# Who writes the source number into the scattered rows: a graph network's edge sort on one Trainium2 core

## The chip, the cores and the metric

The kernel runs on one core of a Trainium2 chip (trn2). The metric is the device time of one execution in microseconds; lower is better. An engine is named by its job (TensorE, VectorE, ScalarE, GpSimd, SyncE) or, in code and rows, as PE, DVE, ACT, POOL, SP.

## The reference, cut to what matters

Four graph layers on 3125 nodes of 256 features, each ahead of a residual sum. The change touches only what is computed for the first, and the order of the edges that the others read:

```
edge_index = stack([src, dst])            # 50000 edges, sorted by dst
h = maximum(layernorm(x), 0)
h = (h * node_vec1) @ L0_weight
x = x + relu(segment_sum(edge_weight[:, None] * h[edge_col], edge_row, 3125) + L0_bias)
                                          # edge_row = src, edge_col = dst
... three more layers, which gather by src and sum by dst
```

The first layer reads rows by `dst`, by which the edges are sorted, and sums them by `src`, by which they are not.

## The kernel before, in words

**The tiling.** Edges are cut into chunks of 128, one edge a partition. There are C = 392 chunks of edges (392 x 128 is 50176), and 24 more that stand for the bounds between the 25 node tiles: CX = 416. Eight chunks are a unit (GROUP = 8), so there are 52 units.

**The stage around the change** (one block, lines 744 to 1148) brings the rows of the first layer from the order of `dst` into the order of `src`, through a buffer `sent` in HBM:

1. VectorE makes one-hots of the low bytes of the node numbers: per unit two of 128x1024 as bytes (`one_hots_of`, line 894), which SP stores for the later layers, and one of 128x1024 in bf16 (line 899), `hot_e`, for this stage.
2. TensorE expands chunk i (`expand`, line 1119): three bf16 matmuls of the one-hot with the parts of the node table give 128 rows of 256 features in one of three PSUM banks `ps_e`.
3. ScalarE (line 864) scales a bank by the edge weights and writes it into row buffer i % 16 of `rows`, [128, 16, 260]. The row is 260 floats wide: 256 features, the source number in column 256 (F), and three zeros.
4. POOL scatters the buffer (line 872), one indirect DMA of 128 rows of 1040 bytes, to the places `rank_i` in `sent`, and the DMA counts up `row_out` of that buffer.
5. The 416 chunks fall into four sublists of 104 chunks (13 units). When all scatters of a sublist have landed, SP loads its 128 tiles back (line 853, `back`, 12 buffers, 130 KB each); VectorE makes a one-hot `hot_a` out of the source numbers in column F (`sort_hot`, line 1040), TensorE multiplies it with the 256 features (`sum_up`, line 1126, fp32, three banks `ps_a`), and VectorE adds the bank to the node tile `x_sb` (`add`, line 1051). There are 512 such sums.

**The order of the work** is written out by hand. `plan[q]` says which sums belong to unit q: none in units 0 to 13, some ten (128 over 13 units) in each of the units 14 to 51, and all that is left after the last unit. TensorE goes through a unit chunk by chunk, an expansion and then one or two sums. VectorE does, in unit q, the one-hots of the unit two ahead, small odd jobs of `extras(q)` (among them one `hot_hi`, line 1031, in 25 units), then `put_src(q + 1)`, and then, for each sum of the plan, `sort_hot(j)` and `add(j - 2)`. Each engine takes its instructions in this order and waits where one can't start.

**The source numbers.** `put_src(q)` (line 901) copies the eight columns of source numbers of unit q from `src_x` into column F of half of the 16 row buffers, one copy of 128x8. The half is free when the eight scatters of unit q - 2 have landed, so from q = 2 on it waits for `row_out` of all eight buffers. POOL waits at the start of each unit for `src_put`, and for each chunk for `row_made`, which ScalarE counts up when a row is written. ScalarE itself waits, for i of 16 and up, for `row_out` of the one buffer that it is to fill:

```
act.wait_ge(expanded, i + 1)
if i >= S:
    act.wait_ge(row_out[i % S], 16 * (i // S))
act.activation(rows[:, i % S, 0:F], ps_e[i % 3][:, 0:F], ACT.Copy, scale=w_x[:, i:i + 1]).then_inc(row_made, 1)
```

TensorE's expansion i waits for `row_made` of chunk i - 3, the bank's last reader. At the end of the stage, when all chunks are expanded, SP first reloads x (lines 841 and 842, into the space `parts0`, which the rows show as `parts<-in_x`) and then the tiles of the last sublist.

Of the kernel before, what the change touches and what calls it, by code (L numbers as in the profile page):

```python
# [21 lines left out]
ACT = mybir.ActivationFunctionType  # L22
# [25 lines left out]
def gnn_kernel(nc, a, out):  # L48
    N, F = a["x"].shape
# [22 lines left out]
    WM = F + 4  # L72
    PIECES = 26
    PW = KS * NT * SC // PIECES
    GROUP = 8
# [5 lines left out]
    S = 2 * GROUP  # L81
# [15 lines left out]
    def sb(stack, name, shape, dt, side="left"):  # L97
        names[0] += 1
        return stack.enter_context(nc.sbuf_tensor(f"{name}_{names[0]}", shape, dt, side=side))
# [5 lines left out]
    def sem(stack, name):  # L105

        names[0] += 1
        s = stack.enter_context(nc.semaphore(f"{name}_{names[0]}"))
        stack.callback(lambda: nc.sync.sem_clear(s))  # L109
        return s  # L110

    with top:
# [49 lines left out]
        row_out = [top.enter_context(nc.semaphore(f"row_out{s}")) for s in range(S)]  # L162
# [3 lines left out]
        with ExitStack() as ph, nc.Block() as block:  # L166
            made = sem(ph, "made")

            @block.gpsimd
            def _(pool):  # L170
                pool.iota(iota[:, :], [[1, P]], 0, 0, allow_small_or_imprecise_dtypes=True).then_inc(made, 1)
                pool.iota(part[:, :], [[0, 1]], 0, 1, allow_small_or_imprecise_dtypes=True).then_inc(made, 1)
                pool.memset(ident[:, :], 0.0).then_inc(made, 1)
                pool.memset(row0[:, :], 0.0).then_inc(made, 1)
                pool.memset(x_sb[:, NT - 1, :], 0.0)
                pool.memset(norm[:, :], 0.0)
                pool.memset(ones[:, :], 1.0).then_inc(made, 1)
                pool.wait_ge(made, 5)
                pool.affine_select(out=ident[:, :], in_=ident[:, :], compare_op=ALU.not_equal, fill=1.0, base=0,
                                   pattern=[[-1, P]], channel_multiplier=1).then_inc(made, 1)  # L180
                pool.memset(row0[0:1, :], 1.0).then_inc(made, 1)
                pool.wait_ge(made, 7)


        with ExitStack() as ph:
# [3 lines left out]
            src_x = sb(ph, "src_x", [P, CX], fp32)  # L189
# [554 lines left out]
            with ExitStack() as st, nc.Block() as block:  # L744
                UNITS = CX // GROUP
# [9 lines left out]
                rows = sb(st, "rows", [P, S, WM], fp32)  # L755
# [18 lines left out]
                spread_made = sem(st, "spread_made")  # L774
                expanded = sem(st, "expanded")
                row_made = sem(st, "row_made")
                src_put = sem(st, "src_put")
                asked = sem(st, "asked")
                answered = sem(st, "answered")
                begun = sem(st, "begun")  # L780
# [77 lines left out]
                @block.scalar  # L858
                def _(act):
                    for i in range(CX):  # L860
                        act.wait_ge(expanded, i + 1)
                        if i >= S:
                            act.wait_ge(row_out[i % S], 16 * (i // S))
                        act.activation(rows[:, i % S, 0:F], ps_e[i % 3][:, 0:F], ACT.Copy, scale=w_x[:, i:i + 1]).then_inc(row_made, 1)  # L864

                @block.gpsimd
                def _(pool):
                    for i in range(CX):
                        if i % GROUP == 0:
                            pool.wait_ge(src_put, i // GROUP + 1)  # L870
                        pool.wait_ge(row_made, i + 1)
                        pool.indirect_dma_start(out=sent, out_offset=bass.IndirectOffsetOnAxis(ap=rank_i[:, i:i + 1], axis=0),  # L872
                                                in_=rows[:, i % S, :], in_offset=None).then_inc(row_out[i % S], 16)

                @block.vector
                def _(dve):
# [11 lines left out]
                    def one_hots_of(m):  # L888

                        r = m % LOW  # L890
                        dve.wait_ge(low_in[r], 16 * (m // LOW + 1))
                        if m >= LOW:
                            dve.wait_ge(hot_out[r], 16 * (m // LOW))
                        dve.tensor_scalar(hot8[:, r, :], low[:, r, :], part[:, 0:1], float(ONE_FP8), ALU.is_equal, ALU.mult).then_inc(hot_made, 1)
                        if m % 2 == 0:
                            q = m // 2
                            if q >= 3:
                                dve.wait_ge(expanded, GROUP * (q - 2))
                            dve.tensor_scalar(hot_e[:, q % 3, :], low[:, r, :], part[:, 0:1], None, ALU.is_equal).then_inc(spread_made, 1)  # L899

                    def put_src(q):

                        s = q % 2 * GROUP
                        if q >= 2:
                            for r in range(s, s + GROUP):
                                dve.wait_ge(row_out[r], 16 * (q // 2))
                        dve.tensor_copy(rows[:, s:s + GROUP, F], src_x[:, q * GROUP:(q + 1) * GROUP]).then_inc(src_put, 1)  # L907

                    NB = NT - 1

# [124 lines left out]
                    def sort_hot(j):  # L1035

                        if j >= HOT:
                            dve.wait_ge(product, j - HOT + 1)
                        dve.wait_ge(back_in[j % SA], 16 * (j // SA + 1))
                        dve.tensor_scalar(hot_a[:, j % HOT, :], iota[:, :], step_f[:, j:j + 1], back[:, j % SA, F:F + 1],  # L1040
                                          ALU.add, ALU.is_equal).then_inc(sorted_made, 1)

                    def add(j):
                        if j % 8 == 0:
                            _, at[0] = nc.values_load_multi_w_load_instructions(
                                tile_s[0:1, j:j + 8], engines=(mybir.EngineType.DVE,), min_val=0, max_val=NT - 1,
                                skip_runtime_bounds_check_because="a count of at most NT - 1 tiles")
                        t = at[0][j % 8]
                        dve.wait_ge(product, j + 1)
                        dve.wait_ge(added, j + 1)  # L1050
                        dve.tensor_tensor(x_sb[:, bass.ds(t, 1), :], x_sb[:, bass.ds(t, 1), :], ps_a[j % 3][:, 0:F].unsqueeze(1),  # L1051
                                          ALU.add).then_inc(added, 1)

                    dve.memset(rows[:, :, F + 1:WM], 0.0)
                    put_src(0)
                    put_src(1)
                    for m in range(4):
                        one_hots_of(m)
                    for q in range(UNITS + 1):
                        for m in (2 * q + 4, 2 * q + 5):  # L1060
                            if m < pieces_n:
                                one_hots_of(m)
                        extras(q)
                        if 1 <= q < UNITS - 1:
                            put_src(q + 1)
                        late = 2
                        for n, j in enumerate(plan[q]):
                            sort_hot(j)
                            if j >= late:
                                add(j - late)  # L1070
# [7 lines left out]
                def _(pe):  # L1078
# [49 lines left out]
                    for q in range(UNITS + 1):  # L1128
                        if q < UNITS:
                            if q < PN:  # L1130
                                _, tiles = nc.values_load_multi_w_load_instructions(
                                    tile_first[0:1, q * GROUP:(q + 1) * GROUP], engines=(mybir.EngineType.PE,), min_val=0, max_val=NT - 1,
                                    skip_runtime_bounds_check_because="a node's number shifted")
                            else:
                                tiles = [i - C + 1 for i in range(q * GROUP, (q + 1) * GROUP)]
                            count = len(plan[q])
                            for e in range(GROUP):
                                expand(q * GROUP + e, tiles[e])
                                for j in plan[q][count * e // GROUP:count * (e + 1) // GROUP]:
                                    sum_up(j)  # L1140
                            answer(q)
                        else:
                            for j in plan[q]:
                                sum_up(j)
# [833 lines left out]
```

## Time and profile before

| | |
|---|---|
| median of 3 runs | 3705.79 us (3705.76 to 3709.24) |
| the profiled execution | 3698.64 us |
| its span, first to last instruction | 3697.4 us |
| busy share of the span: PE, DVE, ACT, POOL | 60%, 64%, 39%, 56% |
| mean granted clock of TensorE | 0.777 |
| first and last scatter (line 872) start | 190.2 and 944.4 us |
| first and last add (line 1051) start | 342.8 and 1051.1 us |

Times in the rows are microseconds from the start of the span, unless a line says ns. An engine's busy time leaves out its waits, and issuing a DMA counts as busy only for POOL's indirect DMAs. "Idle before <- X" is time in which an engine stood still ahead of an instruction, and X is what ended it; "issue" is time in which it waited for nothing that the profile shows. PEclk is the clock granted to TensorE: 1.00 is 2.4 GHz, 0.50 is 1.2 GHz. DMA share is the mean busy share of the core's 16 DMA engines. "To landing" is the time from the issue of a DMA to its end.

### The profile page before, as it was taken

What the parts mean: (1) busy time and instruction counts of PE and PEld (TensorE: products, weight loads), DVE (VectorE), ACT (ScalarE), POOL (GpSimd) and SP (SyncE); (2) the same over time, 40 slices, a digit from 0 to 9 for tenths busy, and PEclk for the clock granted to TensorE, in tenths of its full rate; (3) what the DMA queues carried; (4) which work ended last, traced back from release to release, by engine and by line L of the source; (5) the groups of instructions that cost most, each with busy time, mean ns of one, the idle gap of its engine ahead of it and who ended that gap; (6) DMA issues with size and microseconds to landing.
All of it is one profiled execution on the core that took longest, in us unless ns stands there. A gap on an engine that the chain in (4) does not pass through costs nothing. (4 is left out here: it accounts for less than half of the span.)

```text
span 3697.4 us, 58485 instructions
## 1 busy us (share of the span) xinstructions
PE 2228.6 (60%) x11420; PEld 1364.0 (37%) x11420; DVE 2375.2 (64%) x6507; ACT 1425.6 (39%) x4779; POOL 2057.9 (56%) x2213
## 2 busy tenths in 40 slices
PE   3454556566767367772736677248777757367762
PEld 2233444344446333331624433123343336233331
DVE  5853555555769877756547755695555559877655
ACT  2232222222023199984335344220000023299983
POOL 2576444445107177773367777127777717277772
PEclk7676777778888699986659978576767778699985
DMA  2055565665737033332633333113333327033333
GB/s 50 2 168 167 175 183 169 178 176 174 209 101 221 23 103 106 105 106 74 206 98 106 105 106 106 59 43 105 105 106 106 106 69 224 22 103 106 106 105 104
DMA packets 285056, 433.03 MB, mean 117 GB/s; under 512 B 56485, under 2 KB 221284, under 8 KB 284772
## 3 DMA queue, kind: packets, MB, share of 16 engines
q0 software_dynamic: 95232, 261.03, 23.3%
q1 hardware_dynamic: 161768, 146.25, 14.4%
q10 hardware_dynamic: 27772, 22.75, 2.0%
q8 instruction: 82, 1.34, 0.2%
q14 instruction: 202, 1.65, 0.1%
HBM read 345.00 MB, written 84.83 MB: 116 GB/s over the span
## 5 line engine op out<-in xcount | busy, mean ns | idle before, releaser
L1309 POOL DMA_INDIRECT ring<-table,gidx_d x1568 | 1489.4, 950 | 862.4 <-POOLq L1151 354.6
L1739 PE MATMUL ps<-ring,hot 128*128 x3328 | 1232.2, 491 | 572.4 <-ACT ring L1687 200.9
L1725 DVE TENSOR_TENSOR acc<-acc,ps 128x265 f32 (+2 forms) x1664 | 709.4, 426 | 584.0 <-PE ps L1739 479.7
L1739 PEld LDWEIGHTS ps<-ring,hot 128*128 128x128 f32 x3328 | 649.8, 225 | 1154.2 <-issue 1099.0
L1687 ACT ACTIVATE ring<-ring,edge_aux 128x64 f32<-128x64 f32 (+1 forms) x3528 | 958.8, 354 | 271.6 <-DMA ring<-table,gidx_d 264.7
L872 POOL DMA_INDIRECT sent<-rows,rank_i x416 | 418.5, 1006 | 350.8 <-ACT rows L864 283.5
L1126 PE MATMUL ps_a<-back,hot_a 128*128 128x256 f32 x1024 | 365.4, 464 | 270.9 <-DVE hot_a L1040 270.9
L864 ACT ACTIVATE rows<-ps_e,w_x 128x256 f32<-128x256 f32 x416 | 194.5, 474 | 582.8 <-PE ps_e L1119 572.5
L1706 DVE TENSOR_SCALAR hot<-iota,local_d 128x128 f32<-128x128 f32 x1664 | 377.6, 304 | 15.1 <-issue 15.1
L1126 PEld LDWEIGHTS ps_a<-back,hot_a 128*128 128x128 f32 x1024 | 194.3, 229 | 340.1 <-DVE hot_a L1040 325.8
L1051 DVE TENSOR_TENSOR x_sb<-x_sb,ps_a 128x256 f32 x512 | 215.6, 421 | 91.8 <-PE ps_a L1126 80.1
L1260 ACT ACTIVATE dev<-var 128x25 f32<-128x25 f32 x3 | 0.7, 225 | 705.1 <-DVE var L154 705.1
L1119 PE MATMUL ps_e<-parts,hot_e 128*128 x1176 | 233.3, 332 | 25.2 <-DVE hot_e L899 16.3
L1490 PE MATMUL ps_s<-parts,hot_s 128*128 128x100 bf16 (+1 forms) x3528 | 191.3, 209 | 57.5 <-DVE picked L1429 54.3
L1429 DVE TENSOR_TENSOR picked<-ps_s,hot_hi 128x400 f32<-128x400 f32 (+1 forms) x245 | 186.7, 769 | 33.0 <-PE ps_s L1490 24.5
L1040 DVE TENSOR_SCALAR hot_a<-iota,step_f,back 128x128 f32<-128x128 f32 x512 | 185.9, 363 | 16.0 <-DMA back<-sent 15.8
L1490 PEld LDWEIGHTS ps_s<-parts,hot_s 128*128 128x128 fp8e4 x3528 | 164.0, 105 | 71.6 <-issue 70.7
L1119 PEld LDWEIGHTS ps_e<-parts,hot_e 128*128 128x128 bf16 x1176 | 139.2, 119 | 128.9 <-issue 73.3
L907 DVE COPY rows<-src_x 128x8 f32<-128x8 f32 x52 | 9.1, 177 | 269.8 <-DMA sent<-rows,rank_i 269.8
L1220 PE MATMUL prod<-W_sb,f_t 128*128 128x264 f32 (+2 forms) x400 | 132.8, 458 | 0.0
L1421 DVE TENSOR_REDUCE at_src<-picked 128x400 f32 (+1 forms) x245 | 120.9, 500 | 0.1
L1207 PE MATMUL turn<-ident,normed 128*128 128x128 f32 x150 | 31.3, 294 | 115.6 <-ACT normed L1268 111.6
(300 smaller groups left out, 1695.5 us busy)
## 6 DMA issues: line engine op xcount, KB each, us to landing
back<-sent SPq DMA_DIRECT2D x512, 130.0 KB, 2.7
ring<-table,gidx_d POOLq DMA_INDIRECT x1568, 2.8
hot_s<-one_hots SPq DMA_DIRECT2D x147, 128.0 KB, 3.6
hot_d<-one_hots ACTq DMA_DIRECT2D x147, 128.0 KB, 3.7
low<-low_rows SPq DMA_DIRECT2D x98, 128.0 KB, 4.2
one_hots<-hot SPq DMA_DIRECT2D x98, 128.0 KB, 3.7
sent<-rows,rank_i POOLq DMA_INDIRECT x416, 4.1
table<-h_sb SPq DMA_DIRECT2D x10, 640.0 KB, 3.3
```

The costliest lines, as they stand in the source:

```text
L864: act.activation(rows[:, i % S, 0:F], ps_e[i % 3][:, 0:F], ACT.Copy, scale=w_x[:, i:i + 1]).then_inc(row_made, 1)
L872: pool.indirect_dma_start(out=sent, out_offset=bass.IndirectOffsetOnAxis(ap=rank_i[:, i:i + 1], axis=0), in_=rows[:, i % S, :], in_offset= ...
L1051: dve.tensor_tensor(x_sb[:, bass.ds(t, 1), :], x_sb[:, bass.ds(t, 1), :], ps_a[j % 3][:, 0:F].unsqueeze(1), ALU.add).then_inc(added, 1)
L1119: last = nc.tensor.matmul(ps_e[i % 3][:, 0:F], hot_of, of, start=(k == 0), stop=(k == 2))
L1126: nc.tensor.matmul(ps_a[j % 3][:, 0:F], hot_a[:, j % HOT, :], back[:, j % SA, 0:F], start=True, stop=True).then_inc(product, 1)
L1309: pool.indirect_dma_start(out=ring[:, c % SLOTS, 0:F], out_offset=None, in_=table, in_offset=bass.IndirectOffsetOnAxis(ap=gidx_d[:, c:c + ...
L1429: dve.tensor_tensor(picked[:, at, :, :, :].rearrange("p c h t -> p c t h"), ps_s[n % BANKS][:, 0:G * W].rearrange("p (c t h) -> p c t h", ...
L1490: last = nc.tensor.matmul(ps_s[at][:, g * W:(g + 1) * W], hot_s[:, r, (j * G + g) * P:(j * G + g + 1) * P].bitcast(fp8), parts[:, k, :, :] ...
L1687: last = act.activation(ring[:, s, h * ch:(h + 1) * ch], ring[:, s, h * ch:(h + 1) * ch], ACT.Copy, scale=aux[:, c, h:h + 1])
L1706: dve.tensor_scalar(hot[:, b % 2, i, :], iota[:, :], local_d[:, n:n + 1], None, ALU.is_equal).then_inc(hot_made, 1)
L1725: dve.tensor_tensor(acc[:, bass.ds(t, 1), 0:W], acc[:, bass.ds(t, 1), 0:W], ps[n % B][:, 0:W].unsqueeze(1), ALU.add).then_inc(added, 1)
L1739: nc.tensor.matmul(ps[n % B][:, 0:W], hot[:, b % 2, n % STEP_C, :], ring[:, bass.ds(slots[n % B], 1), 0:W].rearrange("p o w -> p (o w)"), ...
```

## The change

ScalarE writes the source number of chunk i itself, one column of 128x1, right ahead of the activation that writes the 256 features of the same row buffer, and behind the same waits. VectorE's copies, their waits for `row_out`, and POOL's waits for `src_put` are gone. POOL waits once, ahead of the first chunk, for the clearing of the three last columns (`ends_clear`), which VectorE did and does at the start. The diff, whole but for a declaration:

```diff
@@ scalar
                         act.wait_ge(expanded, i + 1)
                         if i >= S:
                             act.wait_ge(row_out[i % S], 16 * (i // S))
+                        act.activation(rows[:, i % S, F:F + 1], src_x[:, i:i + 1], ACT.Copy)
                         act.activation(rows[:, i % S, 0:F], ps_e[i % 3][:, 0:F], ACT.Copy, scale=w_x[:, i:i + 1]).then_inc(row_made, 1)
@@ gpsimd
+                    pool.wait_ge(ends_clear, 1)
                     for i in range(CX):
-                        if i % GROUP == 0:
-                            pool.wait_ge(src_put, i // GROUP + 1)
                         pool.wait_ge(row_made, i + 1)
@@ vector
-                    def put_src(q):
-
-                        s = q % 2 * GROUP
-                        if q >= 2:
-                            for r in range(s, s + GROUP):
-                                dve.wait_ge(row_out[r], 16 * (q // 2))
-                        dve.tensor_copy(rows[:, s:s + GROUP, F], src_x[:, q * GROUP:(q + 1) * GROUP]).then_inc(src_put, 1)
...
-                    dve.memset(rows[:, :, F + 1:WM], 0.0)
-                    put_src(0)
-                    put_src(1)
+                    dve.memset(rows[:, :, F + 1:WM], 0.0).then_inc(ends_clear, 1)
...
                         extras(q)
-                        if 1 <= q < UNITS - 1:
-                            put_src(q + 1)
                         late = 2
```

VectorE at the border of two units with sums, before (`hot<-low` are the one-hots in bytes, whose tile's name the listing cuts; L907 is the copy of `put_src`):

```order
L1051 TENSOR_TENSOR x_sb<-x_sb,ps_a_2 128x256
L894 TENSOR_SCALAR hot_156<-low,part 128x1024
L899 TENSOR_SCALAR hot_e<-low,part 128x1024
L894 TENSOR_SCALAR hot_156<-low,part 128x1024
L1031 TENSOR_SCALAR hot_hi<-hi_x 128x392
L907 COPY rows<-src_x 128x8
L1040 TENSOR_SCALAR hot_a<-iota,step_f,back 128x128
```

The same place with the change (lines count 8 less there):

```order
L1043 TENSOR_TENSOR x_sb<-x_sb,ps_a_0 128x256
L894 TENSOR_SCALAR hot_156<-low,part 128x1024
L899 TENSOR_SCALAR hot_e<-low,part 128x1024
L894 TENSOR_SCALAR hot_156<-low,part 128x1024
L1023 TENSOR_SCALAR hot_hi<-hi_x 128x392
L1032 TENSOR_SCALAR hot_a<-iota,step_f,back 128x128
```

The first `hot_a` of a unit follows the one-hots directly. ScalarE at the start of the stage, before:

```order
L858 UNCONDITIONAL_BRANCH
L864 ACTIVATE rows<-ps_e_0,w_x 128x256
L864 ACTIVATE rows<-ps_e_1,w_x 128x256
L864 ACTIVATE rows<-ps_e_2,w_x 128x256
L864 ACTIVATE rows<-ps_e_0,w_x 128x256
```

and with the change:

```order
L858 UNCONDITIONAL_BRANCH
L864 ACTIVATE rows<-src_x 128x1
L865 ACTIVATE rows<-ps_e_0,w_x 128x256
L864 ACTIVATE rows<-src_x 128x1
L865 ACTIVATE rows<-ps_e_1,w_x 128x256
L864 ACTIVATE rows<-src_x 128x1
L865 ACTIVATE rows<-ps_e_2,w_x 128x256
```

Each of the 416 activations has a small one ahead of it, which stands behind the wait for the expansion.

## Rows read from the trace of the kernel before

**Rows 1.** Stretches of the sort: busy us and instructions per engine, clock, DMA.

```profile
core 0: us, PE busy (x) PEld busy (x) DVE busy (x) ACT busy (x) POOL busy (x), PEclk, DMA share, GB/s
188.00:341.00 153.00, 77.77 (x379) 49.85 (x379) 63.33 (x126) 50.77 (x113) 113.39 (x113) 0.68 0.53 166
341.00:945.00 604.00, 362.35 (x1657) 255.97 (x1657) 332.27 (x904) 143.75 (x303) 304.72 (x303) 0.75 0.60 176
945.00:955.00 10.00, 0.00 (x0) 0.00 (x0) 0.00 (x1) 0.00 (x0) 0.37 (x1) 0.50 1.08 362
955.00:1052.00 97.00, 89.66 (x276) 42.82 (x276) 89.89 (x279) 0.00 (x0) 0.00 (x0) 0.98 0.67 180
```

**Rows 2.** Waits of VectorE, 341 to 945 us: total, times, longest.

```profile
DVE rows L907 <- DMA sent<-rows,rank_i: 191.5, 37, 10.4
```

**Rows 3.** Timeline of one unit: start, us, engine, line, instruction, idle before.

```profile
506.36 0.35 DVE L1040 TENSOR_SCALAR hot_a<-iota,step_f,back 128x128 f32<-128x128 f32 x1
...
516.70 0.53 PE L1119 MATMUL ps_e<-parts,hot_e 128*128 x3 [0.36 <-issue]
...
523.20 0.17 DVE L907 COPY rows<-src_x 128x8 f32<-128x8 f32 x1 [4.63 <-DMA sent<-rows,rank_i]
523.31 0.35 DVE L1040 TENSOR_SCALAR hot_a<-iota,step_f,back 128x128 f32<-128x128 f32 x1
...
523.71 1.22 PE L1126 MATMUL ps_a<-back,hot_a 128*128 128x256 f32 x2 [6.49 <-DVE hot_a L1040]
...
525.61 0.47 ACT L864 ACTIVATE rows<-ps_e,w_x 128x256 f32<-128x256 f32 x1 [7.87 <-PE ps_e L1119]
...
526.36 0.96 POOL L872 DMA_INDIRECT sent<-rows,rank_i  x1 [5.94 <-ACT rows L864]
```

**Rows 4.** Line 872, scatters from 188 to 341 us; their idle time before.

```profile
L872 POOL DMA_INDIRECT sent<-rows,rank_i x113: 967/971/1678, 190.2 to 336.7; - x113
...
  ACT rows L864: 20.8, 23
```

**Rows 5.** Line 872 from 341 to 945 us: ns min/median/max; idle; landing.

```profile
L872 POOL DMA_INDIRECT sent<-rows,rank_i x303: 965/971/1374, 345.4 to 944.4; - x152
...
  ACT rows L864: 262.7, 172
...
DMA to landing us min/median/max: 2.4/4.5/7.4
```

**Rows 6.** Stretches of 1 us inside the unit, columns as in rows 1.

```profile
511.00:512.00 1.00, 1.00 (x5) 0.85 (x4) 0.78 (x2) 0.35 (x1) 0.87 (x1) 0.50 0.79 206
...
513.00:514.00 1.00, 1.00 (x9) 0.81 (x8) 1.00 (x4) 0.52 (x2) 0.42 (x2) 1.00 0.53 150
...
519.00:520.00 1.00, 0.00 (x0) 0.00 (x0) 0.00 (x0) 0.00 (x0) 0.70 (x2) 0.51 0.87 268
```

**Rows 7.** Timeline inside the unit, at either level of the clock.

```profile
511.40 1.43 PE L1126 MATMUL ps_a<-back,hot_a 128*128 128x256 f32 x4
...
511.65 0.47 ACT L864 ACTIVATE rows<-ps_e,w_x 128x256 f32<-128x256 f32 x1 [1.02 <-PE ps_e L1119]
512.40 0.97 POOL L872 DMA_INDIRECT sent<-rows,rank_i  x1 [0.53 <-ACT rows L864]
...
513.96 0.47 ACT L864 ACTIVATE rows<-ps_e,w_x 128x256 f32<-128x256 f32 x1 [0.29 <-PE ps_e L1119]
```

**Rows 8.** ScalarE's smallest activations, whole kernel: count, busy us, mean ns.

```profile
L1823 ACT ACTIVATE alphas<-prod 128x2 f32<-128x2 f32 x25 | 4.2, 166 | 0.0
```

**Rows 9.** DMA: queues of SP and POOL, 341 to 945 us; back loads.

```profile
q1 hardware_dynamic: 71195, 65.71, 42.4%
q0 software_dynamic: 14343, 39.79, 16.9%
...
back<-sent SPq DMA_DIRECT2D x512, 130.0 KB, 2.7
```

**Rows 10.** Timeline: two scatters issued beside one-hots of VectorE.

```profile
190.19 1.68 POOL L872 DMA_INDIRECT sent<-rows,rank_i  x1 [14.13 <-ACT rows L864]
...
516.49 1.32 POOL L872 DMA_INDIRECT sent<-rows,rank_i  x1 [0.30 <-issue]
```

**Rows 11.** A stretch of the last sums, columns as in rows 1.

```profile
975.00:1045.00 70.00, 65.49 (x205) 30.30 (x204) 65.26 (x204) 0.00 (x0) 0.00 (x0) 1.00 0.73 197
```

More of the change, by code:

```diff
@@ L776, in gnn_kernel @@
                 row_made = sem(st, "row_made")
-                src_put = sem(st, "src_put")
+                ends_clear = sem(st, "ends_clear")
                 asked = sem(st, "asked")
```

## The prediction, as put on record

> **What bounds the kernel now.** I read the stretches by stage first, then the source column's own line, then one unit of the work instruction by instruction, and last the rates that could take over as the bound. All of this is the first layer's sort of the edge rows; the change touches nothing behind it.
>
> The stage table [rows 1] cuts the sort in four: 188 to 341 us (chunks are expanded and scattered, no sums yet), 341 to 945 us (expanding, scattering and summing together), a gap of 10 us, and 97 us of sums alone. Look at the 604 us in the middle: no engine reaches 61% busy, and DMA stands at 0.60. Nothing there is full, so it is a loop of waits. VectorE's waits [rows 2] show its first part: ahead of the copy of `put_src` it stood idle 191.5 us, 37 times and 5.2 us each, until scatters had landed. One unit of 8 chunks [rows 3] shows who pays. VectorE is through with its one-hots 4.63 us before 523.20, at 518.6, and stands still until then, for a copy of 0.17 us; `hot_a`, queued behind the copy, comes at 523.31; TensorE, which serves its list in order, has waited 6.49 us for it; ScalarE then waited 7.87 us for a product, and POOL 5.94 us for a row. POOL ran dry because VectorE waited for POOL. The same `hot_a` of the unit before starts at 506.36 us, so this unit takes 16.95 us; the average of the 38 units (304 chunks) is 604/38 = 15.9 us.
>
> In the first stretch this wait is hidden: POOL's scatters start at 190.2 us, the 113th at 336.7 us [rows 4], so (336.7-190.2)/112 = 1.308 us each, with idle time for ScalarE of 20.8 us, 14.1 of it before the first. A scatter takes 0.97 us, and at least 0.30 us pass ahead of the next [rows 7, 10], so this stretch is at POOL's own rate already. From 336.7 to the last scatter at 944.4 us [rows 5] the 303 others took 607.7 us, or 2.006 us each, 262.7 us of it POOL's wait for rows.
>
> **The change, part by part.**
> (a) 52 copies of 0.17 us leave VectorE: 9 us, of which the 37 in the middle (6.3 us) stood in the loop; I leave them out of the sum, as too small. The waits ahead of them go too: 191.5 us in the middle stretch [rows 2]. In the first stretch they are worth 0, since POOL's rate covers them.
> (b) What is late next: three rates lie close together.
> POOL: 304.7 us busy for 303 scatters [rows 1] is 1.006 us each, with 0.30 between two 1.306, so 395.7 us for 303, or 10.4 us a unit.
> TensorE and VectorE in turn: 604 - 191.5 = 412.5 us, or 10.9 us a unit, if everything but the wait stays as it is.
> DMA: share 0.60 of 604 us [rows 1] is 362 us of full use, 9.5 us a unit.
> None hides the others fully. The clock should help the second: the granted clock was 0.50 (1.2 GHz) for the first 5 to 6 us of every unit, since TensorE had stood still before it, and 1.00 behind that [rows 6]. A round of one expansion and one sum is read off ScalarE, which takes one row in each: 1.02 us idle and 0.47 busy, 1.49 us, at the low level, and 0.29 + 0.47 = 0.76 us at the high one [rows 7]. In the unit shown TensorE's idle time shrinks from 6.5 to about 1.8 us: its last matmuls end at 517.2, and `hot_a`, 0.35 us, could follow the one-hots at 518.6 [rows 3]. The clock fell in the slice from 519 to 520 us [rows 6], some 2 us after the last matmul. I take no gain for it, nor a loss. Against it stands queueing: DMA at 9.5 of 11 us is 0.86 busy, where the stage has had 0.60. I take 11.0 us a unit, just over the dearest of the three, 1.375 us a scatter: 303 x 1.375 = 416.6 us in place of 607.7. **Gain 191 us.** Bounds: 212 us (POOL's rate, nothing else) and 114 us (DMA queueing, below).
> (c) ScalarE gets 416 activations of 128x1. Nearest row: 128x2, 25 in 4.2 us, 0.166 us each [rows 8]. That is 69 us of work. ScalarE had 143.8 us busy in the middle stretch; with 303 x 0.166 = 50 more it is busy 194 of some 420 us. The new activation stands behind the wait for `expanded`, so each row comes 0.17 us later, and the bank goes back to TensorE as much later. A high-level round of 0.76 us holds one main activation of 0.474 and 0.29 idle [rows 7], and 0.166 fits into that. I take 0; the cover is those 0.29 us, and without it the cost has an upper end of 303 x 0.166 = 50 us.
> (d) ScalarE's wait for a free row buffer was there before and now is the only one. There are 16 buffers; a scatter lands 4.5 us after its issue at the median [rows 5], which is 3 to 4 scatters, so POOL keeps about a dozen rows of stock when TensorE runs ahead. That stock also covers the starts of the second to fourth sublist, where the sums wait for a landing. At the first such start POOL now stood from 337.7 to 345.4 us; this is in the 607.7 us.
> (e) One wait of POOL for the cleared ends: VectorE clears them before its first one-hot, which the first row needs anyway. 0. The order's 52 waits of POOL on `src_put` vanish; they ended before POOL came to them. 0.
> (f) The end: the 10 us before the last sums [rows 1] hold the reload of x (24 tiles of 128 KB, 3.1 MB), ahead of the last back loads, at 362 GB/s. SP issues it when TensorE has expanded all chunks, which will now be further ahead of POOL. The floor is landing 4.5, a back load 2.7 [rows 9] and one `hot_a` 0.35 us, 7.5 us, so the gain is 0 to 3; I take 2. The 97 us of sums stay.
>
> Sum: 191 + 2 = 193 us. The profiled execution took 3698.6 us, 3697.4 of it span, and becomes 3506; the median of the runs lies 7.2 us above it, so 3705.8 - 193 = **3513 us**.
>
> **A rule that speaks against the change.** The rows: the first scatter, issued while VectorE runs one-hots back to back, took 1.68 us, and one beside the one-hots of a later unit 1.32 [rows 10]; one beside the adds took 0.97 [rows 7]. The Trainium skill (SBUF — State Buffer, Who interferes with whom) says that VectorE's two-port modes lock GpSimd out of their shared port for a whole instruction, and descriptors for a DMA of GpSimd's are not written meanwhile; its example goes from about 620 to about 3100 ns. The trace agrees in kind, and not in size. By the row, 3 one-hots a unit add 0.35 us or so to one or two scatters, which is in the 1.006 us mean.
>
> **The rivals.**
> *VectorE, no longer waiting, slows every scatter.* Price 1.68 + 0.30 = 1.98 us for all 416: 824 us from 190.2, the last at 1012 us and not 944.4. **3773 us, slower.** It decides from (944.4-190.2)/415 = 1.82 us a scatter. Against it: 0.97 us beside `hot_a` and the adds, and the first stretch, 1.308 us with the one-hots running. For it: the 1.68. This is the rule's case. Chance 0.04.
> *DMA is full before its share says so.* The highest share over a long stretch of the sort is 0.73 at 197 GB/s [rows 11]. If 0.73 is all that can be had, a unit takes 9.5/0.73 = 13.0 us, 38 of them 494 us, the gain is 114 us: **3592 us**. For it: SP's queue moved 65.7 MB in 42.4% of 604 us, 257 GB/s, POOL's 39.8 MB in 16.9%, 390 GB/s [rows 9], and back loads can come late. Against it: 1.08 at 362 GB/s in the gap [rows 1]. 0.17.
> *The clock stays low.* Eight rounds of 1.49, two single sums of 0.7 (four matmuls, 1.43 us [rows 7]) and 1.8 us of gap are 15.1 us a unit, 574 us: gain 34, **3672 us**. TensorE's rest is shorter than now, which speaks against it. 0.05.
> *The wait only moves*: ScalarE waits for landings where VectorE did, in the same order of turns. Then 3706. But POOL has a stock of rows, and ScalarE waits for one buffer, not for eight at once. 0.03.
> *POOL alone bounds.* Gain 212 + 2: **3492 us**. 0.15.
>
> **How the numbers follow.** Forecast 0.56, with its own range 3497 to 3545; the others as given. The range runs from POOL's floor, 3490, to just over the DMA case, 3600, and leaves out the low clock, the moved wait and the slower case. A measurement of this kernel can tell 0.2%, 7.4 us, from no change. Faster 0.93, within 0.2% 0.03, slower 0.04.
>
> **What would show it.** Right: scatters go from 190 to about 755 us, some 1.37 us apart; POOL over 70% busy there; no wait of `hot_a` for landed scatters; `hot_a` starts right behind the one-hots; DMA share about 0.85; the granted clock 0.8 or more; small activations of 0.17 us; the last sums still 97 us. Wrong: scatters above 1.1 us on average (the port), VectorE waiting for `back` tiles (DMA), TensorE waiting for ScalarE's rows at every round (the cost of (c)), or a granted clock near 0.5.

## The result and the profile after

| | before | changed |
|---|---|---|
| median | 3707.51 us (4 runs, 3705.76 to 3709.64) | 3479.47 us (4 runs, 3479.33 to 3483.86) |
| ratio | | 0.9388 (95% interval 0.9371 to 0.9404) |
| profiled execution; its span | 3698.64; 3697.4 us | 3479.33; 3478.1 us |
| last scatter starts | 944.4 us | 736.3 us |
| last add starts | 1051.1 us | 833.2 us |

The kernel is 228 us faster, where 193 was forecast; 3479.5 us lies below the range (3490 to 3600). The direction was right, and so was the wait that the change removes; what bounds the stage after that was not.

The stretches of the changed kernel, with the columns of [rows 1]:

```profile
188.00:341.00 153.00, 94.87 (x395) 49.98 (x396) 68.34 (x122) 62.42 (x230) 115.03 (x113) 0.61 0.51 162
341.00:700.00 359.00, 282.67 (x1567) 200.57 (x1566) 300.79 (x827) 160.71 (x571) 275.49 (x275) 0.94 0.89 282
```

Against the 604 us of [rows 1], POOL is busy 77% and not 50%, VectorE 84% and not 55%, the DMA share is 0.89 and not 0.60, and the granted clock 0.94 and not 0.75 of 2.4 GHz. In the first stretch POOL makes its 113 scatters as before, at a granted clock of 0.61 and not 0.68.

The scatters (line 872), all of them, then those from 341 to 700 us: duration in ns, first and last start, POOL's idle time ahead of them and what ended it.

```profile
L872 POOL DMA_INDIRECT sent<-rows,rank_i x416: 967/971/1587, 191.8 to 736.3; - x139
...
L872 POOL DMA_INDIRECT sent<-rows,rank_i x275: 967/971/1388, 340.4 to 699.3; - x138
...
  issue: 57.6, 189
  ACT rows L865: 26.2, 86
```

This is the reading of the whole case. 57.6 us in 189 times and 26.2 in 86 are 0.30 us each: POOL never waits longer than the least that passes between two scatters in any row. It waited 262.7 us for rows before [rows 5]. The 303 scatters behind the 113th, which starts at 340.4 us, take 736.3 - 340.4 = 395.9 us, 1.307 us each; before, 607.7.

The waits of the changed kernel, 188 to 720 us: total, times, longest.

```profile
ACT rows L864 <- PE ps_e L1107: 221.6, 254, 26.7
...
ACT rows L864 <- DMA sent<-rows,rank_i: 96.1, 106, 3.0
POOL sent L872 <- issue: 87.5, 287, 0.3
...
DVE hot_e L899 <- PE ps_e L1107: 60.8, 10, 7.3
POOL sent L872 <- ACT rows L865: 49.3, 116, 14.2
...
DVE hot_a L1032 <- DMA back<-sent: 37.7, 6, 15.0
```

VectorE's 191.5 us for landed scatters [rows 2] are gone. ScalarE now waits 96 us for free buffers, 31.7 of them behind 341 us, and that is what a full stock of rows ahead of POOL looks like: a wait on an engine that is not the bottleneck. The same full stock reaches back to the other engines in the first stretch: up to 341 us ScalarE waits 64.3 us for buffers, TensorE 39.9 us for ScalarE, and all of VectorE's 60.8 us ahead of `hot_e` lie there.

The border of two units in the timeline, to be laid beside [rows 3]:

```profile
655.17 0.75 DVE L894 TENSOR_SCALAR hot<-low,part 128x1024 uint8<-128x1024 uint8 x1
...
655.44 1.33 POOL L872 DMA_INDIRECT sent<-rows,rank_i  x1 [0.30 <-issue]
...
655.84 0.75 DVE L899 TENSOR_SCALAR hot_e<-low,part 128x1024 bf16<-128x1024 uint8 x1
...
656.50 0.76 DVE L894 TENSOR_SCALAR hot<-low,part 128x1024 uint8<-128x1024 uint8 x1
...
657.07 1.02 POOL L872 DMA_INDIRECT sent<-rows,rank_i  x1 [0.30 <-ACT rows L865]
657.18 0.33 DVE L1032 TENSOR_SCALAR hot_a<-iota,step_f,back 128x128 f32<-128x128 f32 x1
...
657.56 0.70 PE L1114 MATMUL ps_a<-back,hot_a 128*128 128x256 f32 x2 [1.11 <-DVE hot_a L1032]
```

`hot_a` follows the one-hots with no pause, TensorE has waited 1.11 us and not 6.49, and POOL goes on at its pace beside all of it. The granted clock stays at 1.00, also in the two slices in which TensorE is least busy (columns as in [rows 1]):

```profile
656.00:657.00 1.00, 0.45 (x3) 0.20 (x3) 1.00 (x2) 0.51 (x2) 0.77 (x1) 1.00 0.89 253
657.00:658.00 1.00, 0.44 (x2) 0.40 (x3) 1.00 (x4) 0.05 (x1) 0.93 (x1) 1.00 1.00 340
```

Beside these one-hots two scatters take 1.33 and 1.02 us.

### The profile page after: what moved, and what is told of

The parts are those of the page before. It is cut to its first block and busy times, and to the rows that moved or that the text cites. A ratio compares the mean times of both kernels' runs of the same rounds, so it can differ in the third digit from the quotient of the medians.

```text
span 3478.1 us, 58598 instructions
## 1 busy us (share of the span) xinstructions
PE 2187.0 (63%) x11420; PEld 1320.9 (38%) x11420; DVE 2358.3 (68%) x6455; ACT 1463.1 (42%) x5195; POOL 2057.0 (59%) x2213
## 5 line engine op out<-in xcount | busy, mean ns | idle before, releaser
L1114 PE MATMUL ps_a<-back,hot_a 128*128 128x256 f32 x1024 | 319.6, 414 | 112.6 <-DVE hot_a L1032 112.5
L1107 PE MATMUL ps_e<-parts,hot_e 128*128 x1176 | 223.0, 311 | 61.4 <-ACT rows L865 41.2
L1114 PEld LDWEIGHTS ps_a<-back,hot_a 128*128 128x128 f32 x1024 | 165.6, 198 | 179.5 <-DVE hot_a L1032 170.3
L864 ACT ACTIVATE rows<-src_x 128x1 f32<-128x1 f32 x416 | 84.2, 202 | 329.4 <-PE ps_e L1107 221.6
L1032 DVE TENSOR_SCALAR hot_a<-iota,step_f,back 128x128 f32<-128x128 f32 x512 | 180.0, 352 | 60.3 <-DMA back<-sent 58.6
L1417 DVE TENSOR_TENSOR picked<-ps_s,hot_hi 128x400 f32<-128x400 f32 (+1 forms) x245 | 185.9, 766 | 31.9 <-PE ps_s L1478 26.3
L1107 PEld LDWEIGHTS ps_e<-parts,hot_e 128*128 128x128 bf16 x1176 | 122.9, 105 | 162.6 <-issue 112.0
```

The source lines that it names most:

```text
L1107: last = nc.tensor.matmul(ps_e[i % 3][:, 0:F], hot_of, of, start=(k == 0), stop=(k == 2))
L1114: nc.tensor.matmul(ps_a[j % 3][:, 0:F], hot_a[:, j % HOT, :], back[:, j % SA, 0:F], start=True, stop=True).then_inc(product, 1)
L1417: dve.tensor_tensor(picked[:, at, :, :, :].rearrange("p c h t -> p c t h"), ps_s[n % BANKS][:, 0:G * W].rearrange("p (c t h) -> p c t h", ...
```

## The experiments

All start from the changed kernel unless they say so. "Scatter span" is the time from the start of the first scatter to that of the last, "tail" that from the start of the last scatter to the start of the last add; I use them because the first scatter starts anywhere from 187.6 to 193.5 us. Before: 754.2 and 106.7 us. Changed: 544.5 and 96.9 us. Where no range is given, the time is that of a single execution.

### POOL gets a small job more: e1_pool_extra

```diff
                         pool.wait_ge(row_made, i + 1)
+                        pool.memset(idle[:, i:i + 1], 0.0)
                         pool.indirect_dma_start(...)
```

> The changed kernel, and POOL clears one column of 128 floats ahead of each of the 416 scatters, a job that waits for nothing. Its smallest memset in the trace takes 0.10 us. If POOL's own rate sets the end of the scatters, each comes later by the memset and what lies between two POOL instructions, 0.10 to 0.20 us, so the last scatter starts 42 to 83 us after 736.3 and the kernel takes 3521 to 3562 us. If the DMA engines set it (share 0.89), POOL has slack: at most a few us more, under 3490. If the turns of TensorE and VectorE set it: the same, under 3490.

Measured: 3474.7 us, scatter span 545.2 us. By the expectation this speaks against POOL as the bound. The timeline shows why it doesn't:

```profile
559.91 0.97 POOL L874 DMA_INDIRECT sent<-rows,rank_i  x1 [0.19 <-issue]
560.88 0.11 POOL L873 MEMSET idle<- 128x1 f32 x1
561.18 0.97 POOL L874 DMA_INDIRECT sent<-rows,rank_i  x1 [0.19 <-issue]
```

The memset runs inside the 0.30 us, of which 0.19 are left, and the scatters still start 1.27 us apart. The edit put no load where it was meant to. Of the 4.8 us less, 4.2 are the stage's earlier start (187.6 us and not 191.8), whose cause is open. The experiment says nothing of the bound.

### POOL gets a longer job: e1b_pool_longer

```diff
+                        if i >= 1:
+                            pool.wait_ge(idle_made, i)
                         pool.wait_ge(row_made, i + 1)
+                        pool.memset(idle[:, :], 0.0).then_inc(idle_made, 1)      # 128x512
```

> The memset of 128x1 in e1_pool_extra fitted into the 0.30 us between two scatters (0.11 us, and 0.19 idle in place of 0.30), so it put no load on POOL's pace. Here it is one of 128x512 ahead of each scatter. The trace's memsets of 128x128 and 128x256 take 0.19 and 0.30 us, so this one some 0.52. If POOL's rate sets the end of the scatters, the period of 1.31 us grows by 0.22 (all of the gap can be filled) to 0.52 us (none of it), and the kernel by 92 to 216 us, to 3570 to 3695 us. If the DMA engines or the turns of TensorE and VectorE set it, the first 0.1 us or so of a longer period is free, and it stays under 3550.

Measured: 3664.2 us, 185 us slower than the changed kernel. Scatters, and two rows of the timeline:

```profile
L877 POOL DMA_INDIRECT sent<-rows,rank_i x416: 977/977/1465, 193.5 to 923.1; - x139
```

```profile
559.99 0.54 POOL L876 MEMSET idle<- 128x512 f32 x1
560.69 0.98 POOL L877 DMA_INDIRECT sent<-rows,rank_i  x1 [0.17 <-issue]
561.66 0.54 POOL L876 MEMSET idle<- 128x512 f32 x1
```

The period goes from 1.27 to 1.67 us here, and on average from 1.312 to 729.6/415 = 1.758. All of the 0.446 us x 415 = 185 us comes out at the end of the kernel: POOL's rate sets the end of the scatters.

### Fewer bytes for DMA: e2_half_back

```diff
-  sp.dma_start(back[:, j % SA, :],          sent...[bass.ds(chunks[j % 8], 1), :, :])
+  sp.dma_start(back[:, j % SA, WM // 2:WM], sent...[bass.ds(chunks[j % 8], 1), :, WM // 2:WM])
```

> The changed kernel, but the back loads bring only the right half of each row (130 of 260 floats, 520 bytes), the left half of the buffers is cleared once, and so the first half of the sums is left out. The DMA bytes of a unit fall from 2.90 to 2.25 MB. If POOL's rate sets the pace, the scatters stay 1.31 us apart and the last starts at 736 us, give or take 5; the kernel takes 3475 to 3482. If the DMA engines' load sets it, the pace falls with the bytes: 20 us or more off, under 3460.

Measured: 3478.0 us, scatter span 544.4. From 341 to 700 us:

```profile
341.00:700.00 359.00, 278.06 (x1563) 198.43 (x1561) 301.14 (x829) 160.03 (x568) 275.17 (x275) 0.94 0.74 217
```

The kernel leaves out half of each sum. The DMA share falls from 0.89 to 0.74, 282 GB/s become 217, and POOL makes the same 275 scatters. DMA at 0.89 was not in the way.

### The wait without the change: e5_before_24

The kernel before, with a third set of eight buffers:

```diff
-    S = 2 * GROUP
+    S = 3 * GROUP
...
-                        s = q % 2 * GROUP
-                        if q >= 2:
+                        s = q % 3 * GROUP
+                        if q >= 3:
                             for r in range(s, s + GROUP):
-                                dve.wait_ge(row_out[r], 16 * (q // 2))
+                                dve.wait_ge(row_out[r], 16 * (q // 3))
```

> The kernel before, with 24 row buffers in place of 16: VectorE still copies the source numbers, but the buffers that it waits for were scattered two units earlier, not one. If the gain came from VectorE's wait for fresh scatters alone, most of it comes here too: scatters 1.31 us apart, a time of 3480 to 3500, with a copy's 0.18 us a unit in VectorE's turn. If it matters that ScalarE writes the number (a wait per buffer, no copy), the gain is partial: 3550 to 3650.

Measured: 3485.7 us, scatter span 544.4. VectorE's waits from 341 to 945 us:

```profile
DVE hot_a L1040 <- DMA back<-sent: 25.3, 6, 16.7
DVE rows L907 <- DMA sent<-rows,rank_i: 20.9, 13, 5.2
```

The copies are all there, their wait has fallen from 191.5 to 20.9 us, and the scatters are as fast as in the changed kernel. Who writes the number doesn't matter for them; that VectorE waited for scatters of the last unit did. Of the 6.3 us by which it is behind the changed kernel, 5.6 are in the tail (102.5 us), see below.

### The wait put back: e7_wait_back, and e7b_wait_back_small_first

```diff
                         extras(q)
+                        if 1 <= q < UNITS - 1:
+                            for r in range((q + 1) % 2 * GROUP, (q + 1) % 2 * GROUP + GROUP):
+                                dve.wait_ge(row_out[r], 16 * ((q + 1) // 2))
+                            dve.nop(nofuse=True)
```

> The changed kernel, with the waits of VectorE put back at their old place (eight buffers of the unit before last, an empty instruction behind them) and nothing else: ScalarE writes the numbers. If the wait is the whole cost, the time goes back to 3700 to 3712 us, with about 190 us of waits between 341 and 945 us. If a good part of the gain came from the copies or from POOL's waits, it stays under 3650.

Measured: 3717.9 us, the kernel before beside it 3706.6. VectorE waits as it did, and so does POOL (341 to 945 us):

```profile
POOL sent L872 <- ACT rows L865: 272.8, 167, 7.7
...
DVE hot_a L1032 <- DMA sent<-rows,rank_i: 201.4, 37, 10.4
```

The wait alone takes the whole gain away. The time lies 6 us above the upper end of what was expected; a second kernel puts the small activation ahead of the wait for the expansion, to see whether it is the cause:

> e7_wait_back came out at 3717.9 us, 11 us above the kernel before on the same chip, and its last scatter starts 770.5 us after its first, against 754.2. With VectorE's wait in place the loop has no stock, so ScalarE's small activation may be what is added: 0.11 us of delay on the last row of a unit and on the first. Here it stands ahead of the wait for the expansion, off that path. If it is the cause, the 11 us go: 3704 to 3711. If the empty instruction or the wait's form is the cause, it stays at 3714 to 3720.

Measured: 3710.6 us, the kernel before beside it 3709.3; scatter span 764.1 where e7_wait_back had 770.5 and the kernel before 754.2. The small activation's delay could do that in a loop without stock, but it is not shown. In e7_wait_back the first scatter alone takes 4.26 us and in e7b_wait_back_small_first 1.68, ahead of the loop; the 303 scatters behind the 113th take 620.1 and 617.0 us. And 13 runs of the kernel before, taken beside e3_small_first, spread from 3702.9 to 3719.0 us, while these two kernels have one time each.

### The small activation: e3_small_first and e4_small_thrice

```diff
-                        act.wait_ge(expanded, i + 1)
                         if i >= S:
                             act.wait_ge(row_out[i % S], 16 * (i // S))
                         act.activation(rows[:, i % S, F:F + 1], src_x[:, i:i + 1], ACT.Copy)
+                        act.wait_ge(expanded, i + 1)
```

> The changed kernel, with ScalarE's small activation ahead of the wait for the expansion, behind the wait for the free buffer, so that it runs while TensorE expands. If POOL's rate bounds and its stock of rows covers ScalarE's delay, nothing changes: 3476 to 3483 us. If the 0.1 to 0.2 us on the path of each row cost something, it is up to 416 x 0.1 = 40 us faster; I would see 3440 to 3470.

Measured: 3479.21 us (3475.09 to 3481.64), ratio to before 0.9366 (0.9350 to 0.9382), scatter span 543.6. No difference.

> The changed kernel with two more small activations per chunk, between the two that are there, into columns of their own. They delay each row by some 0.11 us each, as the main one starts 0.11 us behind the small one. If POOL's stock of rows covers ScalarE, nothing: 3475 to 3484 us. If ScalarE's path counts, 416 x 0.22 = 92 us at most, and over 3500.

Measured: 3480.3 us. The main activation then stands 0.2 us further back in each chunk, and nothing comes of it. The term that the prediction set to 0 is 0, with room to spare, as long as POOL has stock.

### Half the buffers: e6_ring8

`S = GROUP`, 8 row buffers in place of 16.

> The changed kernel with 8 row buffers in place of 16. A buffer is held some 0.7 us for filling, 1.0 for the scatter and 4 to 6 until it has landed, so of 8 at most 3 can be in stock ahead of POOL. If the stock is what keeps POOL fed over TensorE's pauses (the one-hots, some 2 us a unit, and three sublist starts of up to 16 us), POOL runs dry: 30 to 100 us slower, 3510 to 3580. If the stock does not matter, 3475 to 3485.

Measured: 3488.0 us. Waits of ScalarE and POOL, 188 to 740 us:

```profile
ACT rows L864 <- DMA sent<-rows,rank_i: 252.6, 274, 5.7
...
POOL sent L872 <- issue: 93.9, 308, 0.3
...
POOL sent L872 <- ACT rows L865: 46.5, 108, 13.9
```

The expectation failed: POOL doesn't run dry. Its scatter span is 546.5 us, 2 more, and its first scatter accounts for them: it takes 4.26 us here and 1.59 in the changed kernel; the 303 behind the 113th take 395.0 us. ScalarE's wait for buffers grows from 96 to 253 us and stays harmless. The long pauses at the sublist starts shrink by themselves: VectorE waits 29.7 us for back loads in all where it waited 58.6, which fits that TensorE, held closer to POOL by 8 buffers, arrives there later. Of the 8.5 us that are lost, 6.8 are in the tail, 103.7 us and not 96.9.

### The tail: e8_before_reload_late and e9_after_reload_late

SP reloads x not when the last unit ends but ahead of the back loads of the last 64 sums:

```diff
-                        if q == UNITS:
-                            sp.wait_ge(expanded, CX)
-                            ... reload of x
                         for j in plan[q]:
+                            if j == J - 64:
+                                sp.wait_ge(expanded, CX)
+                                ... reload of x
```

> The kernel before, with SP's reload of x behind the back loads of all but the last 64 sums. If the 10 us ahead of the last sums came from the reload's place in SP's list, most of them go: 3697 to 3702 us, and the last add comes 97 to 101 us behind the last scatter, not 106.7. If the landing of the last scatters makes the gap, nothing changes: 3706 us.

> The changed kernel with the same move of the reload. There the reload is issued 20 us before the last scatter, so by the reading that the changed kernel's shorter tail comes from hiding the reload under POOL's stock, little is left to win: 0 to 4 us, 3475 to 3480. If the reload still costs what it did, 6 to 10 us.

Measured: 3710.47 us for the kernel before with this edit (ratio 0.9999, 0.9989 to 1.0009), and 3489.39 us (3486.82 to 3491.81) for the changed one, 10 us slower than e3_small_first on the same chip. In e8 the time is that of "nothing changes", but not for its reason: the 10 us gap goes, as expected, down to 4.23 us of landing, and the reload then stalls the back loads in the middle of the last sums. VectorE's waits from 938 us on:

```profile
DVE hot_a L1040 <- DMA back<-sent: 13.3, 3, 8.8
```

Those 13.3 us in three waits stand where 15.8 us stood in one, and the tail is 104.7 us against 106.7. The expectation of e9 failed: its tail grows from 96.9 to 104.1 us, with one wait of 7.87 us behind the reload. So the reload costs 8 to 9 us in both kernels that issue it among the last sums (8.83 and 7.87 us), and of the places tried it is nearly free in one: while POOL still works off its stock. How far ahead of the last scatter it is issued, and the tail, over kernels that issue it at the end of the last unit:

| | reload issued before the last scatter by | tail |
|---|---|---|
| e7b_wait_back_small_first | 5.5 us | 106.9 us |
| before | 5.6 | 106.7 |
| e7_wait_back | 5.6 | 106.7 |
| e5_before_24 | 9.9 | 102.5 |
| e6_ring8 | 10.3 | 103.7 |
| e1_pool_extra | 20.1 | 95.8 |
| e4_small_thrice | 20.2 | 96.0 |
| changed | 20.5 | 96.9 |
| e3_small_first | 20.5 | 97.0 |
| e1b_pool_longer | 28.1 | 95.7 |

In the large, more lead goes with a shorter tail, up to some 20 us; neighbours differ by about 1 us the other way too (e5_before_24 and e6_ring8, and those at 20). In the changed kernel SP issues the reload at 715.8 us and the last ten sums of the third sublist start at 734.4, while POOL scatters until 736.3.

```profile
L841 SPq DMA_DIRECT2D parts<-in_x x1: 402/402/402, 715.8 to 715.8; - x1
```

```profile
734.42 0.36 DVE L1032 TENSOR_SCALAR hot_a<-iota,step_f,back 128x128 f32<-128x128 f32 x1 [18.89 <-DMA back<-sent]
...
736.33 0.97 POOL L872 DMA_INDIRECT sent<-rows,rank_i  x1 [0.30 <-issue]
...
743.22 0.34 DVE L1032 TENSOR_SCALAR hot_a<-iota,step_f,back 128x128 f32<-128x128 f32 x1 [0.77 <-DMA back<-sent]
```

The `hot_a` at 743.22 is the first of the last sublist: the ten sums run beside the landing of the last scatters, and VectorE waits 0.77 us where the two meet. Before, the ten started behind the reload, 10.6 us after the last scatter:

```profile
955.00 0.34 DVE L1040 TENSOR_SCALAR hot_a<-iota,step_f,back 128x128 f32<-128x128 f32 x1 [15.84 <-DMA back<-sent]
```

### What stands behind POOL: e10_linear

```diff
+                    def write(i):
+                        act.wait_ge(row_made, i + 1)
+                        act.dma_start(sent[i * P:(i + 1) * P, :], rows[:, i % S, :]).then_inc(row_out[i % S], 16)
                     for i in range(CX):
                         ...
+                        if i >= 1:
+                            write(i - 1)
```

> The changed kernel with POOL's rate taken away: ScalarE's queue writes each row buffer to the next 128 rows of `sent` by a plain DMA, one chunk behind, and POOL issues nothing. The sort into the order of src is left out. It shows the bound behind POOL's in units 14 to 51. If the term of the prediction for TensorE and VectorE in turn is right as a bound (10.9 us a unit, the old mix of clock levels), or queueing of DMA makes 11 us, a unit takes 10.9 us or more there, no less than with POOL's scatters (10.45). If the clock at its high level shortens the turns to eight rounds of 0.76, two sums of 0.4, the one-hots of 2.35 and a restart of 0.4, a unit takes 9.5 to 10 us, near the DMA engines' 9.5.

Measured: 3392.8 us. The 416 writes start from 190.5 to 633.1 us. From 330 to 660 us, and the DMA view of 330 to 633 us:

```profile
330.00:660.00 330.00, 264.63 (x1460) 188.75 (x1457) 276.22 (x776) 148.02 (x523) 0.00 (x0) 0.94 0.98 298
```

```profile
DMA packets 98822, 91.65 MB, mean 302 GB/s; under 512 B 10977, under 2 KB 98774, under 8 KB 98774
...
sent<-rows ACTq DMA_DIRECT2D x261, 130.0 KB, 4.9
```

261 chunks in 303 us are 1.161 us each, 9.3 us a unit. The DMA share is 0.98 now, and TensorE and VectorE, which the prediction took to need 10.9 us a unit, keep up with 9.3. POOL issues nothing here, so the run does not show how fast VectorE would be beside POOL's scatters.

## Why the prediction was wrong

Its profiled execution was to be 3505.6 us; it was 3479.3, 26.3 us less. Of these, by its own steps:

- **(b), the unit's 11.0 us: 20.8 us, the step that failed.** It worked out three rates, POOL's 10.4 us a unit, TensorE's and VectorE's 10.9, DMA's 9.5, and took a value above the dearest for their meeting and for queueing. Measured: 395.9 us for the 303 scatters where POOL's rate alone gave 395.7. Two things were wrong in it. The 10.9 was no rate: it was what was left of a stretch in which TensorE worked at the low clock for a third of each unit, behind the wait that the change removes; the granted clock went from 0.75 to 0.94, and e10_linear shows 9.3 us or less. The prediction saw the clock and wrote "I take no gain for it". How much of the 10.9 was the clock is not shown, as no run has the low clock without the wait. And queueing cost POOL nothing, with 16 buffers between the engines and with 8 (e6_ring8), at a DMA share of 0.89 (e2_half_back).
- **(f), the tail: 7.8 us.** 2 us forecast, 9.8 measured. The step saw that the reload would be issued further ahead of POOL, but put landing, back load and `hot_a`, 7.5 us, as a floor ahead of all the last sums. The ten sums of the third sublist run beside them and cover them all but 0.77 us.
- **The first stretch: -3.7 us.** The 113th scatter starts at 340.4 us and not 336.7: the first starts 1.6 us later, and a pace of 1.327 for 1.308 us gives the rest. That rest lies in the scatters themselves, since POOL's pauses are the same: the 113 take 115.3 us together and not 113.4, and 16 of them take over 1.1 us where 6 did. Behind the sort 1.4 us more are gained. The causes are open.
- **From the profile to the median: 7.2 us.** The prediction carried over that the profiled execution of before lay 7 us below the median. The changed kernel's lies at its median. The profiled execution of before is the fastest of all those on record: 13 others on one chip spread from 3702.9 to 3719.0 us, and those of e3_small_first over 7 us. Part of it lies in the loop: with the reload moved and nothing else (e8_before_reload_late), the 303 scatters behind the 113th take 612.8 us and not 607.7. In the eight kernels that scatter at POOL's own pace (the changed one, e1_pool_extra, e2, e3, e4, e5, e6 and e9) they take 394.7 to 398.0 us. A loop without stock seems to repeat itself less well; no experiment was made for it.

20.8 + 7.8 - 3.7 + 1.4 = 26.3 us, and with 7.2 the 33.5 us between 3513 and 3479.5. Step (b) is the largest term, and it had the wrong bound. But with it put right the forecast is the rival "POOL alone bounds", 3492 us, still above the measured 3479.5 and inside the range. It took the tail and the carried-over 7.2 us as well to bring the time below 3490.

Point by point besides: (a) was right, VectorE's wait is the whole mechanism, shown both ways (e5_before_24, e7_wait_back). (c), 0 for the small activation, was right in size (e3_small_first, e4_small_thrice), though one takes 0.203 us and not 0.166, and what covers it is POOL's stock of rows and not only the 0.29 us of ScalarE's idle time. (d) was half right: POOL was never starved, but it doesn't take 16 buffers; 8 do (e6_ring8). (e), 0 for POOL's own waits, fits e7_wait_back, where they are gone too and the gain with them.

**The rivals.** "POOL alone bounds" is the one that came true, given a chance of 0.15 and 3492 us; with the tail as measured it would have been some 8 us lower. The slower case, VectorE slowing every scatter, did not come: 1.007 us on average, as before, with VectorE busy 84% of the time. The Trainium skill (SBUF — State Buffer, Who interferes with whom) says that a VectorE instruction in a two-port mode, if it comes first, keeps GpSimd off their shared port for its whole length. The trace agrees in kind, in the 1.33 us beside the one-hots above, and over the 416 scatters at the size that the rows of before gave it; no row shows in which mode a one-hot runs. A single scatter can be held much longer, 4.26 us (last section). The DMA case is refuted by e2_half_back and e10_linear. The clock did not stay low, 0.94. The wait did move in part, to ScalarE (96 us), but POOL never waits because of it. The range's low end was POOL's rate with 2 us of tail, which left no room for another term to be larger.

## What to carry to other kernels

When a wait is removed from a loop, work out what each resource needs by itself (instructions by their durations and least gaps, DMA by its share), and take the largest; here adding nothing for their meeting was right, with 16 buffers between the engines and with 8. Don't use "what is left of the old time" as one of them, since it holds the old stalls' effects, a low clock above all. Where one engine waits for the engine that it feeds, look for what it waits for: here one more set of buffers gives nearly the whole gain with the code as it was. A large transfer at the end of a stage was nearly free here while another engine still had stock to work off, and cost 8 to 9 us among the last sums.

## What the runs showed of the hardware that was not expected

- Between two indirect DMAs of POOL there are 0.30 us in which its engine is free: a memset of 0.11 us fits in at no cost (e1_pool_extra), and of one of 0.54 us some 0.13 are hidden (e1b_pool_longer: the period grows by 0.41, from 1.27 to 1.67 or 1.68). A load added to test a bound must be larger than the gap.
- In e10_linear the 16 DMA engines held a share of 0.98 at 298 GB/s for 330 us, with rows of 1040 bytes to and from HBM beside 1 KB rows, and landing times of 4.9 us at the median where the kernel before had 2.7 (back loads) and 4.5 us (scatters) at 0.60.
- In three of the kernels (e4_small_thrice, e6_ring8, e7_wait_back) the first scatter took 4.08, 4.26 and 4.26 us, where it took 1.56 to 1.68 in most others. It starts while VectorE runs one-hots back to back, and in all three it ends 0.14 us behind the last of them. Here e7_wait_back: 191.52 + 4.26 = 195.78, and 194.89 + 0.75 = 195.64.

```profile
191.52 4.26 POOL L872 DMA_INDIRECT sent<-rows,rank_i  x1 [13.97 <-ACT rows L865]
...
194.89 0.75 DVE L894 TENSOR_SCALAR hot<-low,part 128x1024 uint8<-128x1024 uint8 x1
```

In these rows a run of one-hots without a pause holds a scatter until the run is over. It cost some 2.6 us, once in each of the three; why it happens in them and not in the others, with the same code at that place in e6_ring8 as in the changed kernel, is open.
